# Two small VectorE steps and the loss matmul moved to other places in the chunk loop

## What was changed

`shift_of` is the multiplication of mean and reciprocal deviation that stood at the end of a chunk; for all chunks but the last it now stands behind the first `prod` of the following chunk. `index_of` of chunks 0 to 5 (the search for the positions of the best logits) moves from the end of a chunk to the same place, right ahead of `pick_of`. On TensorE the loss matmul of chunks 1 to 6 goes from behind the second half of the gate matmuls into the middle of that half.

```diff
+            def shift_of(c):
+
+                dve.wait_ge(rstd2_ready, c + 1)
+                dve.scalar_tensor_tensor(out=shift2[:, :], in0=mv2[:, :, 0], scalar=-1.0, in1=rstd2[:, :],
+                                         op0=ALU.mult, op1=ALU.mult).then_inc(shift2_ready, 1)
+
             def chunk(c):
...
+                    if n == 0 and c >= 1:
+                        shift_of(c - 1)
                     if n == 0 and c >= 2:
+                        index_of(c - 2)
                         pick_of(c - 2)
...
                 if c > 0:
                     choose(c - 1)
                     gap_of(c - 1)
+                if last:
                     index_of(c - 1)
-                if not last:
-                    dve.wait_ge(rstd2_ready, c + 1)
-                    dve.scalar_tensor_tensor(out=shift2[:, :], in0=mv2[:, :, 0], scalar=-1.0, in1=rstd2[:, :],
-                                             op0=ALU.mult, op1=ALU.mult).then_inc(shift2_ready, 1)
...
-            def up(c, a, n):
+            def up(c, a, n, between=None):
 
                 for f in (2 * n, 2 * n + 1):
+                    if between and f % 2:
+                        between()
...
                 up(c, 1, 0)
-                up(c, 0, 1)
+                up(c, 0, 1, between=functools.partial(loss, c - 1) if c >= 2 else None)
                 if c >= 2:
-                    loss(c - 1)
                     route(c - 2)
```

More of the change, by code:

```diff
@@ L14 @@
+import functools
 from contextlib import ExitStack
```

## What the kernel has to compute

```
def step(carry, xc):                       # per chunk
    a0, a1, a2, acc = carry
    out = (silu(xc @ a0) * (xc @ a2)) @ a1
    chunk_loss = mean((out - xc) ** 2)
    decay = 1.0 - LR * chunk_loss
    return (a0 * decay, a1 * decay, a2 * decay, acc + chunk_loss), out
...
x = x + fast_weight(layernorm(x))
z = layernorm(x)
probs = softmax(z @ router_w + router_b); topk_p, topk_i = top_k(probs, 2)
... # each row goes to its experts' slots in order, up to a capacity
x = x + sum over k of topk_p[k] * expert[topk_i[k]](z)
```

## Where the time went without the edit

| | |
|---|---|
| median of 3 runs | 157.53 us (157.45 to 159.65) |
| profiled execution | 157.24 us, span 155.6 us |
| TensorE granted clock, mean | 0.883 |
| busy share: PE, DVE, ACT, POOL | 70%, 52%, 36%, 56% |
| chain that ended last: POOL, issue, DMA, DVE, PE | 27%, 27%, 17%, 12%, 8% |

### Profiler output for the unedited kernel

The page is one execution under the profiler, slowest core; times in us unless marked ns, Lnnn a source line. Parts: engine busy times, 40 slices in busy tenths (PEclk is TensorE's granted clock), DMA queues, the critical chain, the costliest instruction groups (busy, mean ns, idle before and its releaser), DMA issues.

```text
span 155.6 us, 2652 instructions
## 1 busy us (share of the span) xinstructions
PE 108.7 (70%) x751; PEld 88.9 (57%) x751; DVE 81.3 (52%) x331; ACT 55.5 (36%) x145; POOL 87.6 (56%) x122
## 2 busy tenths in 40 slices
PE   6897999999999987167959999999788900000000
PEld 2277898989989886143427898869558800000000
DVE  0489799668786676647002675455453440000760
ACT  3162578686874664151005323551350500000000
POOL 4572541667686777857700477777777777730000
PEclk9999999999999999855899999999999996555555
DMA  1689971131313312133154254662543111108995
GB/s 42 207 226 392 317 255 52 41 127 38 104 54 109 119 37 104 52 104 126 52 140 136 67 144 121 190 190 56 186 112 116 36 44 51 48 30 196 228 250 137
DMA packets 16834, 19.60 MB, mean 126 GB/s; under 512 B 2352, under 2 KB 12362, under 8 KB 16822
## 3 DMA queue, kind: packets, MB, share of 16 engines
q1 hardware_dynamic: 14518, 15.19, 33.8%
q0 software_dynamic: 2304, 4.27, 8.4%
HBM read 9.27 MB, written 10.70 MB: 128 GB/s over the span
## 4 chain that ended last, share of the span: by engine, by line
POOL 27%; issue 27%; DMA 17%; DVE 12%; PE 8%; SPq 3%; POOLq 2%; ACT 1%; DVEq 0%
POOL slots L427 14%; POOL chosen L496 9%; DMA chosen<-result,dst 8%; DMA picked<-chosen 4%; SPq L347 2%; DMA xs<-slots 2%; DMA x_all<-in_L_attn_x_dram 2%; DVE result L858 1%; DVE biased L854 1%; DMA slots<-rows,slot_i 1%; PE outp L1053 1%; PE gu L1042 1%; POOL rstd L375 1%; PE outp L922 1%; POOL rstd L415 1%
## 5 line engine op out<-in xcount | busy, mean ns | idle before, releaser
L496 POOL DMA_INDIRECT chosen<-result,dst x40 | 38.9, 972 | 21.8 <-DVE result L858 12.0
L427 POOL DMA_INDIRECT slots<-rows,slot_i x32 | 31.7, 990 | 15.1 <-issue 12.4
L605 ACT ACTIVATE hidden<-gu,b1T 128x256 f32<-128x256 f32 (+1 forms) x32 | 16.5, 527 | 36.0 <-PE gu L1042 34.9
L1053 PE MATMUL outp<-we_sb,hidden 128*128 128x128 f32 x160 | 19.5, 276 | 0.0
L1053 PEld LDWEIGHTS outp<-we_sb,hidden 128*128 128x128 f32 x160 | 18.8, 192 | 0.6
L1042 PE MATMUL gu<-xsT,we_sb 128*128 128x256 f32 (+1 forms) x64 | 18.6, 434 | 0.0
L912 PE MATMUL gu<-xnT_high,w_high 128*128 128x256 f32 x56 | 17.4, 310 | 0.0
L922 PE MATMUL outp<-w_sb,prod 128*128 128x128 f32 x128 | 16.1, 279 | 0.0
L840 DVE COPY xsT<-turned 128x256 f32<-128x256 f32 (+1 forms) x16 | 7.2, 485 | 16.9 <-PE turned L1034 16.9
L913 PE MATMUL gu<-xnT_rest,w_high 128*128 128x256 f32 x56 | 15.8, 282 | 0.0
L914 PE MATMUL gu<-xnT_high,w_rest 128*128 128x256 f32 x56 | 15.8, 282 | 0.0
(11 more groups left out here) (129 smaller groups left out, 176.5 us busy)
## 6 DMA issues: line engine op xcount, KB each, us to landing
slots<-blank SPq DMA_DIRECT2D x1, 2640.0 KB, 9.6
xs<-slots SPq DMA_DIRECT2D x7, 330.0 KB, 3.0
rows_kept<-rows SPq DMA_DIRECT2D x8, 264.0 KB, 2.1
we_sb<-in_L_ffn_w_dram SPq DMA_DIRECT2D x16, 128.0 KB, 2.9
picked<-chosen SPq DMA_DIRECT2D x4, 256.0 KB, 4.4
w_sb<-in_L_attn_w_dram SPq DMA_DIRECT2D x3, 256.0 KB, 3.2
x_all<-in_L_attn_x_dram SPq DMA_DIRECT2D x4, 160.0 KB, 3.5
chosen<-result,dst POOLq DMA_INDIRECT x40
```

The lines of the kernel that those rows point to most:

```text
L427: pool.indirect_dma_start(slots, bass.IndirectOffsetOnAxis(ap=slot_i[:, c, n:n + 1], axis=0), rows[:, c % NR, m, k, :], None, bounds_check ...
L496: pool.indirect_dma_start(chosen, bass.IndirectOffsetOnAxis(ap=dst[:, q, j:j + 1], axis=0), result[:, q, j, :], None, bounds_check=T * TOP ...
L605: act.activation(hidden[:, f, lo:hi], hid_ps[:, 2 * n + f, 0:hi - lo], ACT.Gelu, bias=b1T[:, bass.ds(NEF * e + f, 1)]).then_inc(hid_ready, 1)
L1053: mm = pe.matmul(eo_ps[:, n, j - lo, :], hidden[:, f, j * P:(j + 1) * P], we2_sb[:, q, f, :], start=(f == 0), stop=(f == NEF - 1))
```

## Measured

New time over old: 1.0084, so slower.

The change made the kernel slower: 159.47 us median of 20 executions (158.10 to 160.92) against 157.56 us (157.26 to 159.67), ratio 1.0084 with a 95% interval of 1.0053 to 1.0114, that is 0.8 to 1.8 us. The ratio leaves out the two slowest executions of each kernel, and the median moves by more than it because the executions of the changed kernel stand in two groups: nine at 158.10 to 158.76 us with a mean granted TensorE clock of 0.880 to 0.886, eleven at 159.43 to 160.92 us with 0.865 to 0.876. The profiled execution belongs to the first: 158.76 us, span 157.1 us (157.24 and 155.6 us before).

The account below looks back on a forecast made before the run. The chunk loop was taken as bound by a ring of VectorE (logits to mask) and TensorE (mask to logits). Terms -0.35 + 6 x (0.03 + 0.06) = +0.2 us gave 157.6 us, range 156.7 to 158.5.

Parts of the forecast that it names:

- The ring from logits to mask to logits sets the pace: Later chunks: bound by VectorE from logits to mask, then TensorE, which waits 0.34 us for the mask, to the next logits.
- The first turn gives back about 0.35 us: First turn of the chunk loop: VectorE's 0.75 us idle for chunk 0's reciprocal deviation goes, returning about 0.35 us once.
- The earlier scale is of no use: Six later chunks: the earlier scale lets Silu and prod start sooner, which pick and mask, behind them in order, don't use.
- 0.03 us a chunk on VectorE and 0.06 us on TensorE: Six later chunks: cost per chunk from pick right behind index on VectorE and the earlier loss matmul on TensorE.
- The stall for the square sum: TensorE at the moved loss matmul: stands about 0.1 us a chunk inside the ring, a little of it hidden.
- The sum: Whole loop: -0.35 + 6 x (0.03 + 0.06) = +0.2 us, no change that matters.
- the slower side: Six chunks each lose the whole stall and hop, 0.2 us, and ScalarE's order eats the first gain: 158.7 us.

## Looking back

### Why the prediction failed

The prediction was 157.6 us (156.7 to 158.5), no change that matters; measured were 159.47 us against 157.56, beyond the range and clearly slower (ratio 1.0084, 1.0053 to 1.0114). The main cause is the loss matmul in the middle of the second half of the gate matmuls. It holds TensorE 0.20 us longer in each chunk ahead of the logits, inside the ring that sets the pace of the loop: logits, the choice of the best experts on VectorE, their mask, TensorE's matmuls up to the next logits. With the loss put back behind that half and VectorE's new order kept, the kernel took 157.42 us (157.64 for the kernel before in the same runs), and a steady chunk 6.62 us instead of 6.81. With the loss moved alone it took 158.95 us, and a steady chunk 6.68 us.

The two parts don't simply add up. From the first difference to the last sum, the loop is by the traces 0.24 us shorter than before with VectorE's order alone, 0.63 us longer with the loss alone (less a fall of the clock at its end), and 1.04 us longer with both. In VectorE's old order the earlier scale gave back 0.09 us a chunk of what the moved loss cost; in the new order this is lost.

- *The ring from logits to mask to logits sets the pace.* Right. In the traces before, after and of the four kernels that undid or split the change, a steady chunk is the sum of the same three distances (difference to choice, choice to mask, mask to difference), and only the first two moved; from the mask to the next difference it is 2.52 to 2.53 us in all.
- *The first turn gives back about 0.35 us.* Right, and a little more: the transpose follows the last up matmul by 0.12 us instead of 0.47, and the first turn, from the first chunk's difference to the second's, is 0.45 us shorter.
- *The earlier scale is of no use.* Right for the change as built, but only because of its order on VectorE. With the loss moved alone, choice to mask fell from 1.62 to 1.53 us, by the rows because the reciprocal deviation came earlier too; with index (the search for the positions) behind the multiplication `prod`, as in the change, it took 1.67 us.
- *0.03 us a chunk on VectorE and 0.06 us on TensorE.* This is the step that failed, above all its term for TensorE, 0.06 us where 0.20 was measured, in two ways. The stall for the square sum was rightly worked out as 0.1 us and then cut to 0.06 as partly hidden; with the wait put in alone the turn grew by the full 0.10 us. And the sum had no term for splitting a run of matmuls: with the loss ahead of the half's last matmul, where it waits for nothing, the way to the logits still grew by 0.12 us. In the change it is 0.20 us on TensorE and 0.05 us on VectorE, 0.25 us a chunk and not 0.09.
- *The sum.* -0.35 + 6 x 0.09 became -0.45 and +1.49 us over the other six turns (+0.45, +0.05, +0.25, +0.25, +0.25, +0.24): +1.04 us in the two traces. Even the slower side that was named, 0.2 us a chunk, was below the measured 0.25.
- *No term for the clock.* Nearly half of the 1.91 us between the medians (1.91 - 1.04 = 0.87) isn't in these traces. The executions of both kernels stand in two groups of times, and that part comes from how many stand in the upper one: between the medians of the lower groups alone (158.57 us in nine executions after, 157.46 us in fourteen up to 157.88 us before) it is 1.11 us, near the loop's 1.04. The times before (157.45 to 159.65 us) already showed a second group. With four idle matmuls filling TensorE's last wait for a mask, the change took 158.48 us and the kernel before 157.54 us: 0.94 us apart. A profile of the loss moved alone caught the granted clock falling to 0.51 half a microsecond behind that wait, which made the last down matmuls 3.47 us instead of 2.03. That the change's own slower executions fell in the same place is argued from this and from the filling, not seen in a profile of one. Their lower mean clock (0.865 to 0.876 against 0.880 to 0.886) fits but doesn't place it: a profile with the loss ahead of the half's last matmul has 0.875 too and ran these matmuls in 2.03 us. Whether the upper group is more frequent after the change at all isn't shown. It has 11 of 20 executions, against 6 of 20 above 158.5 us before in the same runs and 17 of 55 of the kernel before in the later ones; a difference like the first arises by chance in one case of five, one like that to all 75 together in one of fifteen (exact tests). TensorE's last wait is 1.13 us against 1.08, and the clock fell in the profile where it was 0.98.

### What to carry to other kernels

Before an operation is moved up in an engine's order, compare the end of its input with the place that it gets, charge the wait in full to everything behind it, and ask whether what becomes earlier is what the ring waits for: here the scale came 0.26 us earlier, and VectorE spent it standing 0.51 us for logits that came 0.20 us later. A run of matmuls is worth keeping whole, since a wait or a foreign matmul in its middle costs time behind it even where the matmul rows show no gap (0.10 and 0.12 us here). Two moves that look independent can meet in one ring: run each alone, and compare the sum with both together (-0.24 and +0.63 against +1.04 us here). Where the times of a kernel stand in two groups, read the granted clock behind each idle time of TensorE before judging a change by its median.

### What the runs showed of the hardware

- A wait in the middle of a run of matmuls shows no gap between the matmul rows: the matmul behind it begins 0.11 us after the one before, as if nothing had happened, but is 0.37 us long for 0.28, and its weight load begins 0.01 us ahead of it for 0.12. The load rows tell where TensorE stood.
- The same pair, 0.36 us with the load 0.03 us ahead, stands in the kernel before at the first up matmul behind the route, and behind the loss matmul that was put ahead of the half's last matmul.
- A loss matmul between two up matmuls that waits for nothing lengthened the way to the logits by 0.12 us against the same matmul next to the route.
- In one profile the granted clock fell to its lower level (0.51 of full speed over 3 us) half a microsecond behind a wait of TensorE of 0.98 us between two runs of matmuls. In the other five profiles without the filling it held through waits of 1.04 to 1.13 us at the same place, so the length of that wait alone doesn't decide it.
